# Layer 1's second scaling moved from the folded matrix to the queries, and the query split moved to GpSimd

**Profile.** How to read it: one execution, slowest core, us unless ns; L and a number is a source line. 1 busy time by engine, 2 the same in 40 slices (tenths; PEclk the granted TensorE clock), 3 DMA queues, 4 the chain that set the end, 5 groups by cost and what they waited for, 6 DMA issues and landing times.

```text
span 281.0 us, 4499 instructions
## 1 busy us (share of the span) xinstructions
PE 277.4 (99%) x1567; PEld 236.8 (84%) x1567; DVE 229.0 (81%) x423; ACT 178.7 (64%) x331; POOL 84.2 (30%) x132
## 2 busy tenths in 40 slices
PE   8999999999999999999999999999999999999996
PEld 8887888888888888888888888888888888888886
DVE  1899978798887998988788898869688687878972
ACT  2699667657756666766567756476576666576541
POOL 1888406805266055900202005510100101000000
PEclk9999999999999999999999999999999999999999
DMA  6211221120010200101010020020201111011202
GB/s 171 53 36 23 58 36 41 38 40 0 0 41 0 37 4 0 39 2 37 0 40 0 0 38 3 23 54 7 69 0 40 38 37 42 0 37 40 57 20 75
DMA packets 12613, 8.97 MB, mean 32 GB/s; under 512 B 2672, under 2 KB 11632, under 8 KB 12592
## 3 DMA queue, kind: packets, MB, share of 16 engines
q0 software_dynamic: 1680, 3.96, 6.8%
q1 hardware_dynamic: 10480, 4.66, 6.0%
q10 hardware_dynamic: 432, 0.07, 0.1%
HBM read 6.56 MB, written 2.13 MB: 31 GB/s over the span
## 4 chain that ended last, share of the span: by engine, by line
PE 99%; DVE 0%; issue 0%; DVEq 0%
PE scores L1033 32%; PE y L1078 30%; PE pT L1051 20%; PE aux L996 4%; PE aux L980 3%; PE aux L975 2%; PE scores L1078 1%; PE aux L908 1%; PE scores L1001 1%; PE aux L902 1%; PE pT L902 1%; PE aux L968 0%; PE scores L1089 0%; PE scores L1095 0%; PE pT L996 0%; PE aux L940 0%
## 5 line engine op out<-in xcount | busy, mean ns | idle before, releaser
L837 DVE TENSOR_SCALAR_CACHE_REDUCE nscores<-scores,c_all 128x1024 f32<-128x1024 f32 x64 | 82.0, 1281 | 23.2 <-PE scores L1033 22.8
L665 ACT ACTIVATE pT_hi<-pT 128x512 fp32r<-128x512 f32 x128 | 69.4, 595 | 24.1 <-PE pT L1051 23.1
L851 DVE TENSOR_TENSOR pT_lo<-pT,pT_hi 128x512 fp32r<-128x512 f32 x128 | 81.9, 682 | 2.0 <-ACT pT_hi L665 1.6
L1078 PE MATMUL y<-pT_hi,v 128*128 128x512 f32 x240 | 79.7, 413 | 0.0
L671 ACT ACTIVATE probs<-nscores,neg_max 128x1024 f32<-128x1024 f32 x64 | 73.9, 1155 | 2.0 <-DVE nscores L837 1.9
L1051 PE MATMUL pT<-ident,probs 128*128 128x128 f32 x512 | 66.8, 273 | 0.0
L1051 PEld LDWEIGHTS pT<-ident,probs 128*128 128x128 f32 x512 | 58.9, 142 | 5.8 <-issue 0.8
L1033 PE MATMUL scores<-r_hi,q_hi 128*128 128x512 f32 x128 | 51.7, 404 | 0.0
L1033 PE MATMUL scores<-r_lo,q_hi 128*128 128x512 f32 x128 | 50.6, 396 | 0.0
L1033 PE MATMUL scores<-r_hi,q_lo 128*128 128x512 f32 x128 | 50.2, 394 | 0.0
L1078 PE MATMUL y<-pT_lo,v 128*128 128x512 f32 x120 | 47.2, 393 | 0.0
(11 more groups left out here) (167 smaller groups left out, 278.8 us busy)
## 6 DMA issues: line engine op xcount, KB each, us to landing
inv_all<-inv_rows POOLq DMA_DIRECT2D x15, 256.0 KB, 4.2
x_in<-in_x_dram SPq DMA_DIRECT2D x8, 256.0 KB, 4.9
out_dram<-o_tok SPq DMA_DIRECT2D x7, 256.0 KB, 2.3
inv_rows<-inv_sum POOLq DMA_DIRECT2D x15, 2.0 KB, 8.3
w_in<-in_L_conv_w_qkv_dram SPq DMA_DIRECT2D x1, 192.0 KB, 3.0
out_dram<-o_tok SPq DMA_DIRECT2D x1, 192.0 KB, 2.1
w_in<-in_L_conv_wq_dram ACTq DMA_DIRECT2D x1, 64.0 KB, 2.8
w_in<-in_L_conv_wk_dram SPq DMA_DIRECT2D x1, 64.0 KB, 2.9
```

The source lines that it names most:

```text
L665: nc.scalar.activation(pT_hi[g % 2][:, PER * half:PER * (half + 1), P * q:P * (q + 1)], pT[half][:], ACT.Copy).then_inc(pT_hi_ready[half], 1)
L837: nc.vector.tensor_scalar(nscores[n % 2][:], scores[n % 2][:], c_all[:, n:n + 1], None, ALU.subtract, ALU.min, accum_out=neg_max[:, n:n + ...
L851: nc.vector.tensor_tensor(pT_lo[g % 2][:, rows, cols], pT[half][:], pT_hi[g % 2][:, rows, cols].bitcast(F32), ALU.subtract).then_inc(pT_lo ...
L1078: last = nc.tensor.matmul(sums(g), vv[s % 2][:, i, :], pp[first // PER % 2][:, i, cols], start=i == 0 and e == 0, stop=i == TILES - 1 and ...
```

**Old kernel.**

| | before |
|---|---|
| median of 3 runs | 282.06 us (281.97 to 282.08) |
| profiled execution | 282.76 us, span 281.0 us |
| TensorE (PE) busy | 277.4 us, 99% |
| VectorE (DVE) busy | 229.0 us, 81% |
| ScalarE (ACT) busy | 178.7 us, 64% |
| GpSimd (POOL) busy | 84.2 us, 30% |
| chain that ended last, by engine | PE 99% |

**Reference program.**

```python
# layer 0, x: (4, 1024, 128)
q, k, v = x @ wq + bq, x @ wk + bk, x @ wv + bv
x = softmax(q @ k.T * 128 ** -0.5) @ v @ wp + bp + x
# layer 1
h = group_norm(x, groups=32, eps=1e-3) * gamma + beta
q, v, k = split(h @ w_qkv + b_qkv, 3)
x = softmax(scale * q @ k.T) @ v @ w_out + b_out + x
```

**Modification.** The scaled and transposed copy of the fold (`Me`, `fold_a`) is gone. ScalarE and VectorE scale and split the transposed fold, which the kernel already held in SBUF, once per image (`matrix_at`), and ScalarE applies the second scaling, with the bias, as it copies layer 1's queries out of the bank into `q_full`. GpSimd then splits these into `q_hi` and `q_lo`; before, ScalarE wrote `q_hi` and VectorE `q_lo` straight from the bank. Layer 0 is as it was.

```diff
-            put(fold_at, 0, "Me", pair, 0)
-            put(fold_at + TILES, 0, "Me", pair, 1)
+            matrix_at[fold_at], matrix_at[fold_at + TILES] = (pair, 0), (pair, 1)
...
+        def queries_ready(s, c):
+            return (q_split_ready, (s - B) * CHUNKS + c + 1) if s >= B else freed(("q", s, c))
...
 # GpSimd
-                        nc.gpsimd.tensor_scalar(fold_a[e][:], folds[:, 0, :P], gn_a[:, e:e + 1], None, ALU.mult
-                                                ).then_inc(w_ready, 1)
...
+                    if kind == "q" and s >= B:
+                        k = (s - B) * CHUNKS + c
+                        cols = slice(c * COLS, (c + 1) * COLS)
+                        pool.wait_ge(*freed((kind, s, c)))
+                        nc.gpsimd.tensor_copy(q_hi[:, cols], q_full[c][:]).then_inc(q_hi_ready, 1)
+                        pool.wait_ge(q_hi_ready, k + 1)
+                        nc.gpsimd.tensor_tensor(q_lo[:, cols], q_full[c][:], q_hi[:, cols].bitcast(F32), ALU.subtract
+                                                ).then_inc(q_split_ready, 1)
...
 # ScalarE
-                    nc.scalar.activation(m_hi[1 + c][:], tiles[:, 0, :], ACT.Copy, scale=gn_a[:, c:c + 1]
-                                         ).then_inc(aux_hi, 1)
+                elif kind == "q" and l:
+                    k = (s - B) * CHUNKS + c
+                    act.wait_ge(bias_a_ready, b // PAIR + 1)
+                    if k >= CHUNKS:
+                        act.wait_ge(q_split_ready, k - 1)
+                    nc.scalar.activation(q_full[c][:], row, ACT.Identity, bias=fb[:, j:j + 1], scale=gn_a[:, j:j + 1]
+                                         ).then_inc(freed(use)[0], 1)
...
+                if n in matrix_at:
+                    pair, e = matrix_at[n]
+                    act.wait_ge(*freed(("fold", 1, 0)))
+                    act.wait_ge(shift_ready, pair + 1)
+                    if pair:
+                        act.wait_ge(*freed(("q", B + PAIR * (pair - 1) + e, 1)))
+                    nc.scalar.activation(m_hi[1 + e][:], folds[:, 1, :P], ACT.Copy, scale=gn_a[:, e:e + 1]
+                                         ).then_inc(matrix_hi_ready, 1)
...
 # VectorE
                 elif kind == "q":
+                    if l:
+                        return
...
+                if n in matrix_at:
+                    pair, e = matrix_at[n]
+                    dve.wait_ge(matrix_hi_ready, PAIR * pair + e + 1)
+                    nc.vector.scalar_tensor_tensor(m_lo[1 + e][:], folds[:, 1, :P], gn_a[:, e:e + 1],
+                                                   m_hi[1 + e][:].bitcast(F32), ALU.mult, ALU.subtract
+                                                   ).then_inc(matrix_ready, 1)
...
 # TensorE
-                elif kind == "Me":
-                    pe.wait_ge(w_ready, 2 * (PAIR * s + c) + 1)
-                    last = nc.tensor.transpose(tiles[:, 0, :], fold_a[c][:], ident[:])
...
                     if l:
-                        pe.wait_ge(*freed(("Me", b // PAIR, b % PAIR)))
+                        pe.wait_ge(matrix_ready, b + 1)
...
                     if n and i % PER == 0:
-                        pe.wait_ge(*freed(("q", s, i // PER)))
+                        pe.wait_ge(*queries_ready(s, i // PER))
```

More of the change, by code:

```diff
@@ L119, in two_layers_of_attention @@
     terms_at = {}
+    matrix_at = {}
     dots_at = {}
@@ L167, in two_layers_of_attention, with read_by_both @@
     outs = [aux_at[k][1] for k in aux_order if aux_at[k][0] == "o"]
-    both = ("q", "v", "wvp", "Me")
-    hi_number = {use: i for i, use in enumerate(aux_at[k] for k in aux_order
-                                                if aux_at[k][0] in both or aux_at[k][:2] == ("xT", 0))}
+    def read_by_both(use):
+        return use[0] in ("v", "wvp") or use[0] == "q" and use[1] < B or use[:2] == ("xT", 0)
+    hi_number = {use: i for i, use in enumerate(aux_at[k] for k in aux_order if read_by_both(aux_at[k]))}
     bank_of = dict.fromkeys(aux_number, "aux")
@@ L206, in two_layers_of_attention @@
         folds = sb("folds", [P, 2, P + 1])
-        fold_a = [sb(f"fold_a{i}", [P, P]) for i in range(PAIR)]
         m_hi, m_lo = ([sb(f"{name}{i}", [P, P], F32R) for i in range(1 + PAIR)] for name in ("m_hi", "m_lo"))
@@ L238, in two_layers_of_attention @@
         q_lo = sb("q_lo", [P, N], F32R)
+        q_full = [sb(f"q_full{c}", [P, COLS]) for c in range(CHUNKS)]
         v_both = [sb(f"v{j}", [P, 2, TILES, P], F32R) for j in range(2)]
@@ L356, in two_layers_of_attention @@
         o_sent = [sem(f"o_sent{i}") for i in range(2)]
+        matrix_hi_ready = sem("matrix_hi_ready")
+        matrix_ready = sem("matrix_ready")
+        q_hi_ready = sem("q_hi_ready")
+        q_split_ready = sem("q_split_ready")
         rest_ready = sem("rest_ready")
@@ L528, in _ @@
                         if pair:
-                            pool.wait_ge(*freed(("Me", pair - 1, e)))
                             pool.wait_ge(*freed(("v", s, V_PARTS - 1)))
                         else:
-                            pool.wait_ge(*freed(("fold", 1, 0)))
                             pool.wait_ge(*freed(("wvp", 1, 0)))
-                        nc.gpsimd.tensor_scalar(fold_a[e][:], folds[:, 0, :P], gn_a[:, e:e + 1], None, ALU.mult
-                                                ).then_inc(w_ready, 1)
                         nc.gpsimd.tensor_scalar(wv_n[:, e, :P], wvp[:], gn_a[:, e:e + 1], None, ALU.mult
@@ L627, in evacuate @@
                                          scale=-1.0).then_inc(freed(use)[0], 1)
-                elif kind == "Me":
-                    act.wait_ge(shift_ready, s + 1)
-                    nc.scalar.activation(m_hi[1 + c][:], tiles[:, 0, :], ACT.Copy, scale=gn_a[:, c:c + 1]
-                                         ).then_inc(aux_hi, 1)
-                elif kind == "q":
[L633 to L638, removed]
+                elif kind == "q" and l:
[5 more added lines that the diff above has]
+                                         ).then_inc(freed(use)[0], 1)
+                elif kind == "q":
+                    act.wait_ge(fb_ready, 1)
+                    nc.scalar.activation(q_hi[:, cols], row, ACT.Identity, bias=fb0[:]).then_inc(aux_hi, 1)
             for use, u in uses(-1, 0):
@@ L695, in read_aux @@
                 elif kind == "q":
-                    bias = fb[:, j:j + 1] if l else fb0[:]
+                    if l:
+                        return
                     cols = q_cols(s, c)
                     row = row[:, :cols.stop - cols.start]
-                    nc.vector.scalar_tensor_tensor(q_lo[:, cols], row, bias, q_hi[:, cols].bitcast(F32),
+                    nc.vector.scalar_tensor_tensor(q_lo[:, cols], row, fb0[:], q_hi[:, cols].bitcast(F32),
                                                    ALU.add, ALU.subtract).then_inc(freed(use)[0], 1)
@@ L709, in read_aux @@
                                                    ALU.mult, ALU.subtract).then_inc(freed(use)[0], 1)
[L710 to L713, removed]
                 elif kind == "v":
@@ L976, in make_aux @@
                 elif kind == "v":
-                    pe.wait_ge(w_ready, 2 * (b + 1))
+                    pe.wait_ge(w_ready, b + 1)
                     pe.wait_ge(*freed(("bias2", b // PAIR, 0)))
```

**Predicted.** The prediction took TensorE to bound the kernel where the change acts. From 282.06 us it took 0.44 for four transposes and 0.1 for shorter bank waits, charging nothing for GpSimd's latency: about 281.5 us, range 281.1 to 282.0.

**Effect.** About level: a run takes 0.15% less time than it did.

Timed again beside each other, the kernel before takes 282.11 us and the changed one 281.76 us (medians of 22 runs each); the ratio is 0.9985, 95% interval 0.9979 to 0.9991. It is faster, by 0.15%, some 0.4 us (0.25 to 0.59 by the interval), and within the 0.2% that counted as no change in the prediction. Single runs of one kernel spread over more than that (281.47 to 282.20 us after), so what follows leans on the traces.

A forecast was written before the change was run, and what follows sets the result against it.

The forecast's parts named there:

- What bounds the kernel: Where the change acts, TensorE is 99% of the chain that ended last; only what leaves or delays its queue counts.
- The main cause: In TensorE's queue, four transposes of the scaled fold go, each 0.11 us in the chain: 0.44 us less.
- The first chunk of queries: At layer 1's first scores, TensorE stands 0 to 0.3 us for GpSimd's split; the bank wait takes most, nothing charged.
- The earlier freeing of the bank: In layer 1, ScalarE alone frees the shared bank after the queries, shortening TensorE's waits a little; credited 0.1 us.
- The sum and the chances: Whole kernel: 282.06 - 0.44 - 0.1, about 281.5 us; faster by over 0.2% 0.46, within 0.2% 0.45, slower 0.09.

**Why the prediction was right, and where a step of it missed.**

**What bounds the kernel: right.** The prediction held that only what leaves or delays TensorE's own queue counts. TensorE is 99% of the chain of work that ended last, before and after. Moving the split of layer 1's queries back to VectorE made VectorE busier than it had been before the change (230.9 against 229.0 us) and left the time at 281.85 us, close to the changed kernel's 281.76; its trace kept 0.26 of the 0.42 us gained, as TensorE's waits for VectorE grew a little.

**The main cause: right.** The kernel is 0.15% faster because four transposes of 0.11 us are gone from TensorE's queue. The prediction took the 0.11 us from the chain, not the instruction's 272 ns. In the trace the changed kernel pulls ahead by 0.11, 0.12, 0.11 and 0.10 us in the four slots that held them, 0.44 us in all. With the transposes put back, and the rest as changed, the kernel took 282.28 us, 1.0006 of the time before (0.9998 to 1.0015).

**The first chunk of queries: right in size.** GpSimd was to finish splitting layer 1's first 512 columns of queries at about 132.1 us on the clock of the trace before, and TensorE to stand for up to 0.3 us. It ended at 131.82 us in a trace that ran 0.39 us ahead by then, which is 132.21 us, and the scores that read it took 1.64 instead of 1.39 us of the chain. That this wait costs little, because the query matmuls behind it wait for the shared bank anyway, held as well: with GpSimd's subtraction done twice the split was ready 1.23 us later, and the place lost 0.94 us more.

**The earlier freeing of the bank: wrong.** The prediction credited 0.1 us for ScalarE alone now freeing the shared bank after the queries. The values' matmuls did gain 0.14 us at layer 1's first scores (0.81 to 0.67), but they only came sooner to a scores wait and a bank wait that were later. What the prediction left out, and so put at nothing, is that ScalarE's copy of the queries now has a second per-partition operand, the scale: it takes 0.78 instead of 0.69 us. ScalarE works on without a gap from that copy (at 129.00 us) through the probabilities to the values' copy (at 132.28 us), VectorE splits the values, and only then is the bank free for the next queries. So the 0.09 us reached TensorE, and the slots around layer 1's first scores lost 0.09 us instead of gaining 0.1. With the scale left out, in one execution, the copy took 0.69 us and that loss was gone; with VectorE splitting the queries instead of GpSimd it was still 0.09 us.

The Trainium skill, page "ScalarE: Activation LUTs", section "What ACT_TABLE_LOAD costs", states that each per-partition pointer operand adds about 93 ns to an activation. An estimate by that figure has the copy about 0.09 us longer, and the traces agree: 777 ns with bias and scale, 688 ns with the bias alone.

**The sum and the chances.** 0.44 us gained, 0.09 lost and some 0.07 us of small shifts give 0.42 us in the trace, against 0.54 forecast; what the shifts come from no run shows, so a part of the credit may be in them. The forecast of 281.5 us stands 0.26 us below the 281.76 measured, inside its range of 281.1 to 282.0, which is wide enough to hold the sum with the credit or without it. The larger chance (0.46) was given to faster by over 0.2%, by a hair over no change (0.45), though the sum's own 0.54 us is 0.19% of 282.06 and lay within no change; with the scale's 0.09 us in the sum instead of the credit, it would have been 0.35 us, 0.12%, and no change clearly the likelier.

**What to carry to other kernels.**

Price an instruction taken from a saturated engine by its piece in the chain that ended last, not by its own duration. When work is moved onto an engine with idle time, follow that engine's next few instructions to whatever frees the buffer that the bound engine wants next: an operand that adds 0.09 us to a copy can show up there. And for changes under 0.3%, line up the two chains from the last point that the change can't have touched, since the start-up alone differed by up to 0.8 us between runs.

**What the runs showed of the hardware that was not expected.**

A scale operand per partition on ScalarE's copy of 128x512 from PSUM costs 0.09 us beside a bias operand (777 against 688 ns).

VectorE's addition of two SBUF tiles, 0.75 to 0.77 us elsewhere, took 0.97 us in the one place where it met a GpSimd subtraction of two 128x512 SBUF tiles, which had begun 0.87 us before it. Its subtractions of an SBUF tile from PSUM took no longer beside GpSimd's in the changed kernel (1.29 us for two in a row, as without GpSimd). The Trainium skill, page "SBUF — State Buffer", section "Who interferes with whom", says that a VectorE instruction with two SBUF inputs contends with a GpSimd instruction that reads SBUF, and one with at most one SBUF input, outside VectorE's 2-port modes, does not; both rows agree. The other way round, in one place of the changed kernel, a GpSimd product of 128x2, begun 0.05 us after such an addition (176.47 and 176.42 us), took 0.75 instead of 0.20 us, and the addition its usual 0.75. And beside GpSimd's scaling of a 128x128 tile that had begun 0.19 us before it (176.56 and 176.75 us in the kernel before) the addition kept its 0.75 us, so not every meeting costs it time. Whether the later of the two stands for the whole of their overlap is not settled here: by the rows of the long addition the two overlap for 0.43 us (163.72 to 164.15) and it grew by 0.22, but GpSimd's ends are rough.
